# Attention layer, neighbour search and layer norm on one core: another order of proof, pieces and last chunks, and a last normalisation group by group

### What is the reference?

```python
# layer 0, x (4096, 512), adj (4096, 4096)
q, k, v = x @ Wq.T + bq, x @ Wk.T + bk, x @ Wv.T + bv
attn = softmax(q @ k.T / sqrt(512) + adj + adj)
x = layernorm(x + attn @ v)
# layer 1, H = 8 heads of 64, A = adj
feats = einsum('nf,hfd->hnd', x, W)
e_self, e_neigh = (feats * a_self).sum(-1), (feats * a_neigh).sum(-1)
dense = leaky_relu(e_self[:, :, None] + e_neigh[:, None, :], 0.2) - 1e10 * (1 - A)
out = relu(softmax(dense) @ feats + b)        # heads side by side: (4096, 512)
x = layernorm(x + out)
```

### Which lines change?

Seven edits. (1) The steps' list of pieces: all 256 pieces lie before step 128. (2) LO_FIRST goes from 222 to 236, so GpSimd takes the low parts of chunks 222 to 235. (3) In the loop over the last ten chunks VectorE's subtraction of a chunk precedes the low part of the chunk before it; the last find and the proof, which stood in that loop, go to steps 129 and 135, and the proof's product and flag leave the path to the last block's transposes: the product uses another bank and the flag is copied after the last normalisation. (4) In the setup ScalarE takes the last block's queries ahead of two of its value tiles. (5) Loads at the start (key pairs, adj chunks, query parts) go two by two or later. (6) In the last normalisation each of the nine groups has its own chain: the deviation of every group comes from ScalarE's squares with bias (VectorE's statistics are gone). (7) ScalarE normalises the even tiles of a group and VectorE the odd ones.

```diff
-        BY_SQUARES = (1, 3, 5)
-        TOGETHER = ((0, 1), (2, 3), (4, 5), (6,), (7,), (8,))
...
-            if LAG <= s < NCP:
-                return 1 if 2 <= s % NP <= 8 else 3
-            return 2 if NCP <= s < NCP + 12 else 0
+            if not LAG <= s < NCP:
+                return 0
+            return 1 if 3 <= s % NP <= 5 else 2 if s % NP in (2, 6, 7, 8) else 3
 
         def pieces_at(s):
             before = sum(piece_load(i) for i in range(s))
-            return range(before, before + piece_load(s))
-
-        assert sum(piece_load(s) for s in range(STEPS)) == NT * NPC
+            return range(min(before, NT * NPC), min(before + piece_load(s), NT * NPC))
+
+        assert sum(len(pieces_at(s)) for s in range(STEPS)) == NT * NPC
...
+        def hi_count(g, n):
+            return {(NB - 2, 2): 3 * NB - 1, (NB - 1, 0): 3 * NB - 3, (NB - 1, 1): 3 * NB - 2}.get((g, n), 3 * g + n + 1)
...
-        LO_FIRST = 2 * (NCP - LAG + 1)
+        LO_FIRST = NC - 20
         TAIL = 12
         PV_ALL = NC - TAIL + 1
...
-                    for p in range(2):
-                        load_pair(p)
                 for kt in range(g * JB, (g + 1) * JB):
                     if kt % JB == 2 and g + 1 < NB:
                         store_x(g + 1)
+                    elif kt % JB == 2:
+                        load_pair(0)
+                        load_pair(1)
                     sp.wait_ge(v_lo, kt + 1)
                     sp.dma_start(v_d[kt], vring[:, kt % NV].rearrange("p a n -> p (a n)")).then_inc(v_out[kt % NV], 16)
...
-                    for c in range(min(2 * s + 4, SLOTS), min(2 * s + 6, SLOTS)):
+
+                    for c in range(min(2 * s + 4, SLOTS), min(2 * s + 8, SLOTS)) if s % 2 == 0 else ():
                         load_adj(c)
...
-                    load_pair(s + NX + 1)
+                    if s % 2 == 0:
+                        load_pair(s + NX + 1)
+                        load_pair(s + NX + 2)
...
-                if s == 6:
+                if s == 8:
                     sp.wait_ge(y_out[1], 16 * (NB // 2))
-                if 6 <= s < 13:
-                    load_y_part(1, s - 6)
+                if 8 <= s < 15:
+                    load_y_part(1, s - 8)
...
-                sp.wait_ge(e_out, min(last, NT - 1))
-                if last == NT:
-                    sp.wait_ge(e_out_last, 1)
+                sp.wait_ge(e_out, last // 2)
+                sp.wait_ge(e_out_odd, last // 2)
...
-            pe.wait_ge(ok_chain, 9)
-            pe.wait_ge(chain_read, 4 * NCP)
-            pe.matmul(S[0][0:1, 0:1], okw[:, 0:1], ones[:, 0:1], start=True, stop=True).then_inc(sums_ready, 1)
...
-            pe.wait_ge(flag_set, 1)
+            pe.wait_ge(ok_chain, 9)
+            pe.matmul(BC[0:1, 0:1], okw[:, 0:1], ones[:, 0:1], start=True, stop=True).then_inc(sums_ready, 1)
             transpose_x1(J0)
...
+                if g == NB - 1:
+                    queries(g)
                 value_hi(g * JB + 2)
                 value_hi(g * JB + 3)
                 if g >= 1:
...
                 if g == 2:
                     act.wait_ge(w1_in, 16)
                     scaled(w1p[:, 0], w1f, W_UP).then_inc(w1_hi, 1)
-                queries(g)
+                if g < NB - 1:
+                    queries(g)
             query_sums_hi(NB - 1)
...
-            def deviation(k):
-                first, last = GROUPS[TOGETHER[k][0]][0], GROUPS[TOGETHER[k][-1]][-1] + 1
-                act.wait_ge(mv_set, NT + sum(len(GROUPS[e]) for e in range(TOGETHER[k][-1] + 1) if e not in BY_SQUARES))
-                act.wait_ge(e_square, sum(JB for e in BY_SQUARES if e <= TOGETHER[k][-1]))
+            def normalise(e):
+                act.wait_ge(e_rstd, e + 1)
+                for t in GROUPS[e][::2]:
+                    nc.scalar.activation(got[:, t, :], got[:, t, :], ACT.Identity, bias=e_nm[:, t:t + 1],
+                                         scale=e_r[:, t:t + 1]).then_inc(e_out, 1)
+
+            for e, tiles in enumerate(GROUPS):
+                first, last = tiles[0], tiles[-1] + 1
+                act.wait_ge(e_neg, e + 1)
+                for t in tiles:
+                    nc.scalar.activation(O[t % JB][:, :], got[:, t, :], ACT.Square, bias=e_mean[:, t, 0:1],
+                                         scale=1.0 / float(D) ** 0.5, accum_out=e_mean[:, t, 1:2]).then_inc(e_square, 1)
+                act.wait_ge(e_square, last)
                 nc.scalar.activation(e_s[:, first:last], e_mean[:, first:last, 1], ACT.Sqrt, bias=eps[:, :],
                                      scale=1.0).then_inc(e_sd, 1)
-
-            def normalise(k):
-                for e in TOGETHER[k]:
-                    act.wait_ge(e_rstd, e + 1)
-                    for t in GROUPS[e]:
-                        if t < NT - 1:
-                            nc.scalar.activation(got[:, t, :], got[:, t, :], ACT.Identity, bias=e_nm[:, t:t + 1],
-                                                 scale=e_r[:, t:t + 1]).then_inc(e_out, 1)
-
-            for k, groups in enumerate(TOGETHER):
-                for e in groups:
-                    if e in BY_SQUARES:
-                        act.wait_ge(e_neg, BY_SQUARES.index(e) + 1)
-                        for t in GROUPS[e]:
-                            nc.scalar.activation(O[t % JB][:, :], got[:, t, :], ACT.Square, bias=e_mean[:, t, 0:1],
-                                                 scale=1.0 / float(D) ** 0.5, accum_out=e_mean[:, t, 1:2]
-                                                 ).then_inc(e_square, 1)
-                deviation(k)
-                if k >= 1:
-                    normalise(k - 1)
-            normalise(len(TOGETHER) - 1)
+                if e >= 1:
+                    normalise(e - 1)
+            normalise(NE - 1)
...
+                if s == NCP + 1:
+                    find(NT - 1)
+                if s == NCP + 7:
+                    prove_single()
             for e in range(2 * (STEPS - TAIL // 2 - LAG + 1), NC):
+                subtract(e)
                 last_lo(e - 1)
-                subtract(e)
-                if e == NC - 4:
-                    find(NT - 1)
-                    prove_single()
             last_lo(NC - 1)
...
-            dve.wait_ge(sums_ready, 2)
-            dve.tensor_copy(flag[:, :], S[0][0:1, 0:1]).then_inc(flag_set, 1)
...
-                dve.wait_ge(e_chain, k * 4 + 4)
-                for e in TOGETHER[k]:
-
-                    t = slice(GROUPS[e][0], GROUPS[e][-1] + 1)
-                    dve.scalar_tensor_tensor(out=e_nm[:, t], in0=e_mean[:, t, 0],
-                                             scalar=float(D) ** 0.5 if e in BY_SQUARES else -1.0, in1=e_r[:, t],
-                                             op0=ALU.mult, op1=ALU.mult).then_inc(e_rstd, 1)
+                dve.wait_ge(e_chain, e * 4 + 4)
+
+                dve.scalar_tensor_tensor(out=e_nm[:, t], in0=e_mean[:, t, 0], scalar=float(D) ** 0.5, in1=e_r[:, t],
+                                         op0=ALU.mult, op1=ALU.mult).then_inc(e_rstd, 1)
+                dve.wait_ge(e_rstd, e + 1)
+                for t in range(first + 1, last, 2):
+                    dve.tensor_scalar(got[:, t, :], got[:, t, :], e_r[:, t:t + 1], e_nm[:, t:t + 1], ALU.mult, ALU.add
+                                      ).then_inc(e_out_odd, 1)
...
-                    if e in BY_SQUARES:
-                        dve.wait_ge(e_sum, last)
-                        dve.tensor_scalar(e_mean[:, first:last, 0], e_tot[:, first:last], -1.0 / float(D) ** 1.5, None,
-                                          ALU.mult).then_inc(e_neg, 1)
-                        continue
-                    for k in range(len(TOGETHER)):
-                        if TOGETHER[k][-1] == e - 1:
-                            last_rstd(k)
-                    counted = sum(len(GROUPS[i]) for i in range(e) if i not in BY_SQUARES)
-                    for t in tiles:
-                        dve.wait_ge(e_sum, t + 1)
-                        dve.bn_stats(e_st[:, t, :], got[:, t, :]).then_inc(stats_set, 1)
-                    for n, t in enumerate(tiles):
-                        dve.wait_ge(stats_set, NT + counted + n + 1)
-                        dve.bn_aggr(e_mean[:, t, :], e_st[:, t, :]).then_inc(mv_set, 1)
-                last_rstd(len(TOGETHER) - 1)
-                dve.tensor_scalar(got[:, NT - 1, :], got[:, NT - 1, :], e_mean[:, NT - 1, 0:1], e_r[:, NT - 1:NT],
-                                  ALU.subtract, ALU.mult).then_inc(e_out_last, 1)
+                    dve.wait_ge(e_sum, last)
+                    dve.tensor_scalar(e_mean[:, first:last, 0], e_tot[:, first:last], -1.0 / float(D) ** 1.5, None,
+                                      ALU.mult).then_inc(e_neg, 1)
+                    if e >= 1:
+                        last_rstd(e - 1)
+                last_rstd(NE - 1)
 
             last_norm()
+            dve.wait_ge(sums_ready, 2)
```

(35 more changed lines are left out.)

### Where does the old version spend its time?

The page is one execution under the profiler, slowest core; times in us unless marked ns, Lnnn a source line. Parts: engine busy times, 40 slices in busy tenths (PEclk is TensorE's granted clock), DMA queues, the critical chain, the costliest instruction groups (busy, mean ns, idle before and its releaser), DMA issues.

```text
span 1740.5 us, 27963 instructions
## 1 busy us (share of the span) xinstructions
PE 1572.2 (90%) x10052; PEld 971.9 (56%) x10052; DVE 1265.2 (73%) x2492; ACT 536.3 (31%) x794; POOL 830.6 (48%) x787
## 2 busy tenths in 40 slices
PE   8989888999999999999999999999999999885910
PEld 3434467666666666666666666666666666432400
DVE  5888666768875886688768866887688668877454
ACT  4545400222232223222322232223222332343225
POOL 2866400446554555454545454545455545434151
PEclk9999999999999999999999999999999999998865
DMA  7366767568766876687569766975697568675057
GB/s 260 131 242 235 273 225 237 188 213 278 236 206 194 303 254 200 207 302 251 197 195 314 247 195 198 311 249 194 203 306 255 190 211 270 224 253 200 25 158 252
DMA packets 188316, 395.11 MB, mean 227 GB/s; under 512 B 20624, under 2 KB 26768, under 8 KB 187024
## 3 DMA queue, kind: packets, MB, share of 16 engines
q1 hardware_dynamic: 183056, 376.52, 65.1%
q0 software_dynamic: 5120, 16.78, 3.0%
HBM read 335.55 MB, written 57.67 MB: 226 GB/s over the span
## 4 chain that ended last, share of the span: by engine, by line
PE 77%; DVE 11%; DMA 4%; ACT 3%; issue 2%; SPq 1%; POOL 1%; another core or an unknown queue 0%; DVEq 0%; ACTq 0%; POOLq 0%
PE O L826 34%; PE S L785 30%; PE X L742 4%; PE O L742 3%; PE S L742 3%; DMA ring<-in_adjT 2%; PE O L785 2%; DVE big L1182 1%; DVE ring L1399 1%; DVE work L1357 1%; PE X L867 1%; ACT ring L1145 1%; DVE ring L1322 1%; DVE cand L1295 1%; DVE vring L1217 1%
## 5 line engine op out<-in xcount | busy, mean ns | idle before, releaser
L826 PE MATMUL O<-vring,ring 128*128 128x512 f16 x2928 | 708.6, 380 | 11.8 <-DVE ring L1399 9.5
L785 PE MATMUL S<-yb,big 128*128 128x256 f16 x4998 | 625.0, 273 | 12.2 <-DVE ring L1331 11.0
L785 PEld LDWEIGHTS S<-yb,big 128*128 128x128 f16 x4998 | 486.4, 98 | 164.8 <-DVE ring L1331 15.0
L698 POOL TENSOR_TENSOR ring<-work,ring 128x512 f16<-128x512 f32 x222 | 265.1, 1194 | 607.0 <-ACT ring L1002 607.0
L826 PEld LDWEIGHTS O<-vring,ring 128*128 128x128 f16 x2928 | 286.2, 98 | 271.0 <-issue 16.8
L1117 ACT ACTIVATE work<-ring 128x512 f32<-128x512 f32 x256 | 160.8, 628 | 796.7 <-DVE ring L1322 764.2
L708 POOL TENSOR_TENSOR work<-work 128x512 f32<-128x512 f32 x248 | 344.6, 1390 | 58.0 <-ACT work L1117 56.8
L1331 DVE TENSOR_TENSOR ring<-S,ring 128x256 f32<-128x256 f32 x476 | 199.8, 420 | 230.4 <-PE S L785 228.5
L1357 DVE TENSOR_TENSOR work<-work,ring 128x512 f32<-128x512 f32 x248 | 215.8, 870 | 0.7
L1336 DVE TENSOR_TENSOR ring<-S,ring 128x256 f32<-128x256 f32 x357 | 150.6, 422 | 56.9 <-PE S L785 50.7
L1322 DVE TENSOR_TENSOR ring<-BC,ring 128x512 f32<-128x512 f32 x256 | 173.9, 680 | 0.6 <-PE BC L852 0.6
(11 more groups left out here) (136 smaller groups left out, 1047.9 us busy)
## 6 DMA issues: line engine op xcount, KB each, us to landing
ring<-in_adjT SPq DMA_DIRECT2D x256, 256.0 KB, 4.3
big<-x_scratch SPq DMA_DIRECT2D x128, 512.0 KB, 6.3
big<-in_adj SPq DMA_DIRECT2D x256, 256.0 KB
vring<-v_scratch SPq DMA_DIRECT2D x244, 256.0 KB, 3.9
yb<-y_scratch SPq DMA_DIRECT2D x56, 256.0 KB, 5.9
y_scratch<-yb SPq DMA_DIRECT2D x7, 1792.0 KB, 9.1
ring<-in_xT SPq DMA_DIRECT2D x8, 1024.0 KB, 7.2
v_scratch<-vring SPq DMA_DIRECT2D x32, 256.0 KB, 2.4
```

The costliest lines, as they stand in the source:

```text
L698: pool.tensor_tensor(ring16[:, e % SLOTS, 1, :], pf[:, e % NPF, :], ring16[:, e % SLOTS, 0, :], ALU.subtract).then_inc(lo_done, 1)
L785: mm = pe.matmul(bank, keys_of(p, keys, a, c), yb[:, b % 2, queries, m, c, :], start=(start and c + a + m == 0), stop=(c == 1 and a == 1), ...
L826: mm = pe.matmul(O[j][:, :], ring16[:, e % SLOTS, a, j * P:(j + 1) * P], values_of(e)[:, m, :], start=(k + a + m == 0), stop=(k == NT - 1 ...
```

### How long did it take before?

| what | us |
|---|---|
| median of 3 runs | 1744.04 |
| the profiled execution: its own time / its span | 1742.32 / 1740.5 |
| TensorE, VectorE, ScalarE, GpSimd busy | 1572.2, 1265.2, 536.3, 830.6 |
| last scoring product (L785) starts | 1494.4 |
| TensorE busy in 1480 to 1520, 1520 to 1560, 1560 to 1600, 1600 to 1620 | 36.73, 31.57, 28.27, 6.29 |
| VectorE busy in 180 to 1440 | 927.12 (74%) |
| granted clock in 1600 to 1620 (share of full) | 0.53 |
| row sums of the last block, then its last features, on the chain | 1623.87 to 1663.69 |
| TensorE's wait for ScalarE L1036 (the last queries), at the start of the scoring | 6.0 |
| TensorE's waits for VectorE L1331 in 180 to 1440 | 21.7 |
| VectorE starts on the last two tiles' features | 1711.15 |
| one gather to the next on GpSimd | 1.25 |
| neighbours' features: first gather, first landing | 1666.67, 1684.31 |
| first square of ScalarE's follows the mean at | 1693.5 |
| last normalisation ends, end of span | 1733.21, 1740.5 |
| DMA in 1680 to 1700, 1700 to 1720, 1720 to 1741 | 201, 205, 301 GB/s |

### What happened to the run time?

Change in run time: -3.0%.

The changed kernel takes 1691.88 us (median of 4 runs, 1688.71 to 1692.93), the kernel before 1743.61 beside it: ratio 0.9698, 95% interval 0.9681 to 0.9715. It is 52 us faster, and the forecast of 1711 us (1702 to 1725) is missed on the fast side. The profiled execution took 1692.14 us, its span is 1690.4 us, its mean granted clock 0.974 of full speed against 0.962.

What follows compares the result with a forecast made beforehand. It took TensorE's 37 us of waits between the last scoring product and the last features as the bound there. The terms 28 + 7 + 3 - 5 = 33 us gave 1711 us, within 1702 to 1725.

Steps and rivals of the forecast that it cites:

- the stage of the last chunks: From the last scoring product to the last features: 28 us of TensorE's 37 us of waits would go.
- the last normalisation: At the kernel's end: starts behind the first group's mean, waits for no group of eight, so ends 7 us earlier.
- earlier last queries: At the start of scoring: saves perhaps 3 of the 6.0 us waited there.
- 24 more scans in the scoring steps: Scoring steps, VectorE at 74%, TensorE already waiting 22 us for it: 5 us lost.
- scans and low parts together: Steps 128 to 139: 24 scans and fourteen low parts leave VectorE, gaining 11 of 20 us that TensorE is held.
- Subtraction before low part: Loop of the last chunks: the next exponential runs beside the low part, 1.3 us less for ten chunks, 13 us.
- Find and proof: Loop of the last chunks: both leave the loop, saving about 4 us.
- The way to a slower kernel: Added pieces stall every scoring block by 5 us, last normalisation gives nothing: 1751 us; chance of slower 0.02.

### Why was the prediction wrong: the order of the loads unseen, one sign wrong, one term too small?

The forecast was 33 us faster, from four terms: 28 us from the stage of the last chunks, 7 from the last normalisation, 3 from earlier last queries, less 5 for 24 more scans in the scoring steps. Measured are 52 us.

**The stage of the last chunks: the mechanism right, 28 us said, 33 measured.** This is the main cause of the outcome, 33.0 of the 50.1 us between the two traces. From the last scoring product to the last block's row sums the kernel before takes 130.9 us and the changed one 97.9. Put back one inside the other, the parts are:

| put back in the changed kernel | stage, us | added |
|---|---|---|
| nothing | 97.9 | |
| find and proof in the loop | 100.4 | 2.5 |
| that, and the 24 scans after the scoring steps | 116.8 | 16.4 |
| that, and 14 low parts on VectorE | 121.9 | 5.1 |
| the loop's order too (this stage of the kernel before) | 130.9 | 9.0 |

- Of the four, the scans' place is half: 16.4 us. The forecast took 11 for scans and low parts together, and 21.5 were measured. It took 20 us of TensorE's idle time as the bound and 11 as the gain; but VectorE's work in this stage stands on the path from one chunk to the next. Most of the 16.4 is VectorE's own work in program order: with the 24 loads left out and the scans kept, the stage is still 113.1 us, so the scans and what goes with them make 12.7 and the loads 3.7. (That 24 scans of 0.68 us are 16.4 us too is chance; without their loads they cost less than that.)
- Subtraction before low part was said to save 1.3 us for each of ten chunks, 13 us. A chunk did fall from 3.15 to 1.68 us, but the stage gained only 9.0 with the other three parts as before. The traces show where the rest is. The seven chunks ahead of the proof give what was said: from the start of VectorE's last two scans to the proof's product it is 26.2 us in the kernel before and 17.2 with only the order changed (1.5 us are lost again ahead of those scans). The other three come behind the proof, and there TensorE, freed by the proof, has its own 36 products of the held-back chunks to do. From the proof's product to those of the row sums it took 10.9 us in the kernel before, where three chunks of 3.15 us set the end, and 9.5 us with only the order changed, where TensorE's 36 products do: 1.4 us less instead of 4. TensorE's timeline of the kernel before, and then of the one with only the order changed:

```profile
1613.83 9.74 PE L826 MATMUL O<-ring 128*128 128x512 f16 x33
1624.01 0.81 PE L826 MATMUL O<-ring 128*128 128x512 f16 x3 [0.43 <-DVE ring L1399]
```

```profile
1593.75 9.56 PE L829 MATMUL O<-ring 128*128 128x512 f16 x36
1603.15 0.95 PE L840 MATMUL X<-vup,work 128*128 128x1 f32 x8
1603.96 7.93 PE L829 MATMUL O<-ring 128*128 128x512 f16 x36
```

- The waits also cost TensorE some of its clock, which the forecast left out. In the kernel before, the granted clock is 0.50 (the lower level, 1.2 GHz) in 1606 to 1616 us, while TensorE waits, and 0.86 in 1616 to 1626; in the changed kernel it is 1.00 (2.4 GHz) from 1538 to 1588 us. In the last lines above the first 36 products, behind a wait of 15.4 us, take 9.56 us and the next 36, at 1.00, take 7.93: 1.6 us of that kernel's stage.
- The low part takes 1.15 to 1.20 us in this loop, and the same instruction 0.68 at its shortest; the long ones lie beside GpSimd's sum (in the kernel before a sum of 1.26 us begins 0.62 us ahead of the low part at 1598.68 us, and the low part ends 0.56 us behind it). The Trainium skill, "SBUF — State Buffer", section "SBUF: two separate sides", says that a VectorE instruction with two SBUF inputs and a GpSimd instruction that reads SBUF exclude each other for a whole instruction, whichever starts first. The trace agrees: the subtraction, with one input in PSUM, keeps its 0.68 us at 1565.79 us of the changed kernel, inside a sum of 1.47 us that begins at 1565.53.
- Find and proof were put at 4 us, and gave 2.5. The 24.2 us which TensorE waited for the proof in the kernel before weren't the proof's: with the proof alone put back in the changed kernel the wait is 5.8 us and the time isn't told from the changed kernel's (1690.7 us, ratio 0.9703 against 0.9698). The wait ended at the proof because TensorE's next instruction waited for it; what made it late was VectorE's work ahead of it in program order.

**The start: 3 us said, 11.7 measured, and by another edit.** The forecast took the last queries' 6.0 us wait, and passed over the order of loads. In the kernel before SyncE, the engine that issues the loads, asked for a key pair first, had to wait for TensorE to end the double step, and only then asked for adj chunks whose own condition had long been met; each landing of about 4.7 us stood open in front of a double step. With only the four adj chunks of a double step asked for together, in the kernel before, the first block's scoring up to its maxima fell from 113.5 to 98.4 us and the whole to 1726.81 us (ratio 0.9925, 0.9892 to 0.9958). With all start loads put back in the changed kernel it took 1700.56 us (ratio 0.9791). The early queries gave nothing: with the old loads and the early queries this stretch is 114.5 us; the 6.0 us wait for ScalarE is gone, and a wait of 9.9 us for VectorE's first read stands there instead. That read stands in program order behind VectorE's last low parts of the setup, and ahead of those VectorE had waited 10.6 us for a value tile of ScalarE's. The start edits together give 3.5 us less than the adj loads alone. No run parts them, but TensorE's waits fit: the changed kernel has that same 9.9 us, and 1.4 us for a query part, where the one with the adj loads alone has 6.1 us for ScalarE.

**The scoring steps: 5 us lost said, 3.2 us gained measured.** The reasoning was from VectorE's share (0.88 in some slices) and from 22 us that TensorE waited for it. But a busy share below one says nothing of what waits, and 15.0 of those 22 us lie ahead of the first maxima, where VectorE itself mostly waited for adj chunks. Between the first maxima and the last scoring product TensorE's waits for VectorE's reads of the scores were 6.7 us before and 3.9 after, and 6.7 again in each changed kernel with the scans put back. The stage is 3.2 us shorter each time the 24 scans come in with their new spread. The traces show where: of eight waits of 0.7 to 1.1 us four are left, and the four that are gone (3.1 us together) all came in the fourth step of a block. Ahead of each of them, in the kernel before, VectorE's running maximum (L1357) took 1.52 to 1.58 us and its low part (L1182) 1.75 beside GpSimd's low part and sum. In the changed kernel the third step has two scans instead of one, so VectorE comes to them at another moment: the maximum takes 0.68 us each time, and the low part about 0.68 twice and 1.65 twice. At the first of the four, before and then after:

```profile
493.39 1.52 DVE L1357 TENSOR_TENSOR work<-work,ring 128x512 f32<-128x512 f32 x1
494.83 1.75 DVE L1182 SCALAR_TENSOR_TENSOR work<-xr,work 128x512 f16<-128x512 f32 x1
497.57 0.83 PE L785 MATMUL S<-yb,big 128*128 128x256 f16 x6 [0.73 <-DVE ring L1331]
```

```profile
482.64 0.68 DVE L1351 TENSOR_TENSOR work<-work,ring 128x512 f32<-128x512 f32 x1
483.24 0.68 DVE L1176 SCALAR_TENSOR_TENSOR work<-xr,work 128x512 f16<-128x512 f32 x1
```

No run moves the spread alone, so this cause is read from the traces and not tried.

**The last normalisation: 7 us said, 5.5 measured on average.** Three traces with the old form take 73.8 to 75.5 us from the first gather to the end, 74.5 on average, and seven with the new one 66.2 to 71.4, on average 69.0. The profiled execution of the changed kernel, the slowest of the seven, shows only 2.4; VectorE stands still for 6.4 us in it. Two of the forecast's readings of this stage were wrong. It took 1693.5 us for ScalarE's first square in the kernel before, which is the second group of squares; the first begins at 1682.2, 15.5 us behind the first gather, and at 10.4 us in the changed kernel, so the earlier start is worth 5 us there, not 7. And the first four gathered tiles have landed at 1674.33 us, not at 1684.31, in the kernel before (VectorE's first sum of them). ScalarE's work grew by 5.3 us (33.4 to 38.7 busy), not 2.

The sum by terms: 33.0 + 11.7 + 3.2 + 2.4, less 0.2, is 50.1 us, the difference of the spans. Beyond the forecast's 33 us, 9 us come from the start, 8 from the scoring steps and 5 from the last chunks, less 5 for the last normalisation in these two traces. The step that failed first is the start's term: it was made of the queries alone, and the loads' order, worth 15.1 us of its stage by itself, had no term at all. The second is the sign of the term for the scoring steps. The third is the size of the one for scans and low parts. (TensorE's work between the last scoring product and the last features is 129.4 us, not 132, so the waits were 40 us and not 37; no term hangs on it.)

The way to a slower kernel that the forecast named, every scoring block stalled by 5 us by its added scans, didn't occur.

### What carries over to other kernels?

Where one engine issues all loads, read its queue as a program: a load that must wait holds every load behind it, so what is free to go must stand ahead of what waits. Look at the chain of waits in every stage that a diff touches, also where the edit looks like tidying. And a long wait that ends at one instruction isn't that instruction's price: take out in thought what stands before it in program order. Work on the path costs time even where its engine's busy share is low: here 12.7 us for 24 scans and what goes with them.

### What did the runs show of the hardware that wasn't expected?

In the last normalisation VectorE stands still before instructions of 0.17 us on 128x4 elements, and the profile names no instruction or transfer of this core that it waits for ("remote"). The timeline after, VectorE:

```profile
1654.34 0.08 DVE L1583 DVE_READ_ACCUMULATOR ring<-ring,big 128x1 f32 x1
1660.84 0.17 DVE L1587 TENSOR_SCALAR yb<-yb 128x4 f32<-128x4 f32 x1 [6.41 <-remote]
```

In 1654 to 1661 us the DMA engines are busy to 0.99 at 347 GB/s with gathers and stores:

```profile
1654.00:1661.00 7.00, 0.00 (x0) 0.00 (x0) 0.59 (x4) 0.00 (x0) 4.73 (x6) 0.50 0.99 347
```

The kernel before has such a stop of 4.9 us (1697.6 to 1702.5 us), with the DMA engines at 0.78. The cause stays open. But the stops go with the length of the last stage in the seven traces that have the same instructions there. VectorE's idle time that the profile puts down to "remote" or "issue" (waiting for nothing that it shows) is 0.4 us where the stage takes 66.2 us, 6.1 to 6.6 where it takes 67.2 to 69.1, and 9.8 to 11.4 where it takes 70.8 to 71.4.
